# Three attentions of a decoder kernel: two sublayers joined into one stream of eight batches, their constants set up and the mixture's results added beside the first batch

## The chip, the cores and the metric

The kernel runs on one core of one Trainium2 chip. The metric is the time of one execution in microseconds (us) as the device measures it; three executions are shown below, and the median stands for them. One execution was profiled, and all rows come from it. In the rows PE is TensorE (PEld its weight loads), DVE is VectorE, ACT is ScalarE, POOL is GpSimd, and SP is SyncE, which here does nothing but wait and issue DMAs. SPq, ACTq and DVEq are the queues of instructions of those engines.

## The reference

The reference is a decoder of four layers with three sublayers each, 12 in all, numbered 0 to 11. The input `x` is 4 batches of 512 rows of 256 numbers (fp32). Every sublayer normalises `x` and adds its result to it:

```python
x = x + _L2_attn_ref(_layernorm(x, axis=-1), L2_attn_w_attn, ...)            # sublayer 6, causal
x = x + _L2_xattn_ref(_layernorm(x, axis=-1), ctx_1024, L2_xattn_Wq, ...)    # sublayer 7, keys and values from ctx_1024
x = x + _L2_ffn_ref(_layernorm(x, axis=-1), ...)                             # sublayer 8, top 2 of 8 experts
x = x + _L3_attn_ref(_layernorm(x, axis=-1), L3_attn_W_qkv, ...)             # sublayer 9, causal
```

Sublayers 4, 6, 7 and 9 are attentions with 16 heads of 16 numbers over 512 positions: `softmax(q k^T * scale) v`, then a projection and a bias. Sublayer 4 attends to a normalised context with a padding mask, 7 to the plain context, 6 and 9 to `x` itself under a causal mask. The scale is 1/4 in sublayers 4, 7 and 9; in 6 it stands behind the softmax. Sublayers 5 and 8 are mixtures of 8 experts, of which each row uses two.

## The kernel before

`x` stays in SBUF for the whole program. The 12 sublayers run one after the other: each is a function that returns one program for each engine, and the engines run these programs in order. They meet at semaphores alone. The semaphore `e.x_done` counts finished batches, and `e.x_free(layer, 0)` is the wait for the end of the sublayer before.

**The attentions 4, 6, 7 and 9** are `turned_attention`. For one batch the work is 64 pairs of (head, block of 128 positions), taken two at a time as `i = 0, 2, ..., 62`. For each two, `maxima_pair` (PE, line 766, with 775 for the causal mask) forms scores with queries along the partitions, and `maximum` (DVE, line 945) takes their row maxima. Later `turned_pair` (PE, lines 791 and 800) forms the same scores the other way round, with the maximum already subtracted, ACT takes the Exp (line 878), and `values` (PE, line 811) multiplies by the values. The maxima run 24 pairs ahead (`LEAD`), so the last 24 places of a pass over one batch do the first 24 maxima of the next batch. Here a pass means one value of the loop variable `b`; pass -1 only prepares batch 0, and pass 4 only finishes batch 3.

Beside these pairs stand jobs, each at a fixed place of the pass (table `NEXT` for the next batch, `LAST` for the batch before): x0, x1 transpose the normalised rows (line 717), q0, q1, k0, k1 project queries and keys (lines 724 and 729), v0, v1 the values (line 733), m0 to m3 turn the maxima into rows (line 738), t, o and y finish the output (lines 742, 745 and 749). All jobs share one PSUM bank, so a job's matmuls start only after the copy of the job before. q and k are split into a high and a low part, and SP moves them with `stack(b, m)` (lines 1059 to 1062) into `turn_qs` and `turn_ks`: 12 DMAs of 128 KB and two small ones (14 in all) for half of the heads. The maxima of a batch wait for its first stack. The maxima rows go by two small DMAs of ACT's queue (line 867), for which `turned_pair` waits.

**The start of such a sublayer.** Once `x_free` comes, POOL copies the weights of q and k into another order, times the scale (lines 980, 981), and sets constants (lines 984 to 992). SP loads the next sublayer's weights (line 3124) and then sets constant rows of `turn_qs` and `turn_ks` by six DMAs (`rows`, line 1067) and two bias columns by two more (lines 1074, 1076). PE and ACT wait for all of this, DVE for POOL's part.

**The mixtures 5 and 8** are `sorted_mixture`. POOL scatters the last expert results to DRAM (line 2186). SP then loads them back batch by batch (line 2218), in two pairs of buffers, and DVE adds them to `x` (line 2158), which ends the sublayer.

Of the kernel before, what the change touches and what calls it, by code (L numbers as in the profile page):

```python
# [590 lines left out]
def turned_attention(nc, e, layer, use, w, cfg):  # L591
# [2718 lines left out]
```

## Time and profile before

| what | value |
|---|---|
| time, median of three executions | 4884.64 us |
| lowest and highest of the three | 4880.9 and 4888.7 us |
| time of the profiled execution | 4887.67 us |
| its span, first to last instruction | 4885.4 us |
| PE busy, share of the span | 3805.6 us, 78% |
| DVE busy | 2605.8 us, 53% |
| ACT busy | 1938.7 us, 40% |
| POOL busy | 1072.3 us, 22% |
| granted TensorE clock, mean | 0.858 |

A busy share is a mean over 12 sublayers with different limits. The span is read from the first instruction to the last, and the profiled time lies 2.3 us above it. A granted clock of 1.0 is 2.4 GHz and 0.5 is 1.2 GHz.

### The profile page before, as it was taken

How to read it: one execution, taken by the hardware profiler on the slowest of the kernel's cores; microseconds unless marked ns; L12 is line 12 of the kernel's file. 1: busy time of each engine (PE TensorE's matmuls, PEld its weight loads, DVE VectorE, ACT ScalarE, POOL GpSimd, SP SyncE). 2: the span in 40 equal slices, each digit the busy share in tenths (PEclk: the TensorE clock that was granted, in tenths of full speed). 3: DMA queues.
4: the chain of work that ended last, by engine and by line, in shares of the span. 5: the costliest groups of instructions: out<-in, count | busy, mean ns of one | idle time of the engine just before them, and what ended most of it. 6: DMA issues, size and time to landing. Idle time of an engine off the chain costs nothing.

```text
span 4885.4 us, 52023 instructions
## 1 busy us (share of the span) xinstructions
PE 3805.6 (78%) x16600; PEld 2031.1 (42%) x16600; DVE 2605.8 (53%) x4814; ACT 1938.7 (40%) x2994; POOL 1072.3 (22%) x1078
## 2 busy tenths in 40 slices
PE   6888888887557999976786965884887965986775
PEld 3444444444323444432335643562335633652324
DVE  5868787883333555545653222543653223536775
ACT  5768575871212454433450212441560212432220
POOL 5656565650000000012201320000001320002111
PEclk9989898899657999987896986997996987988986
DMA  2000000001000000013323123323423133320000
GB/s 84 1 1 0 1 0 0 0 0 54 11 0 14 1 0 0 1 15 51 49 28 140 46 83 40 47 32 47 59 28 142 46 82 42 41 41 18 9 0 17
DMA packets 87455, 155.38 MB, mean 32 GB/s; under 512 B 12608, under 2 KB 48256, under 8 KB 86208
## 3 DMA queue, kind: packets, MB, share of 16 engines
q1 hardware_dynamic: 79232, 131.74, 13.6%
q0 software_dynamic: 7488, 20.46, 1.3%
q8 instruction: 102, 1.67, 0.2%
q14 instruction: 121, 0.99, 0.1%
q10 hardware_dynamic: 512, 0.53, 0.0%
HBM read 78.16 MB, written 16.52 MB: 19 GB/s over the span
## 4 chain that ended last, share of the span: by engine, by line
PE 61%; DVE 16%; issue 6%; DMA 4%; DVEq 4%; ACT 3%; SPq 2%; POOL 1%; POOLq 1%; ACTq 0%
PE ps L1928 6%; PE ps L386 5%; PE ps L1164 4%; PE ps L1174 3%; PE ps L811 3%; PE ps L1946 3%; PE ps L766 2%; PE ps L375 2%; PE ps L791 2%; SPq L1059 2%; DVE turn_negm L945 2%; PE ps L362 2%; DMA turn_qs<-turn_mrow 2%; PE ps L724 1%; DVEq L1310 1%
## 5 line engine op out<-in xcount | busy, mean ns | idle before, releaser
L945 DVE TENSOR_REDUCE turn_negm<-ps 128x2 f32<-128x1024 f32 (+3 forms) x512 | 515.7, 1019 | 351.0 <-PE ps L775 174.9
L878 ACT ACTIVATE turn_pt<-ps 128x1024 f32<-128x1024 f32 (+3 forms) x512 | 435.7, 865 | 484.4 <-PE ps L800 219.2
L1174 PE MATMUL ps<-dist_wt,dist_vp 128*128 128x512 f32 x512 | 275.0, 690 | 84.0 <-DVE ctx_seq L1314 84.0
L93 POOL TENSOR_TENSOR vareps<-mv,epsilon 128x4 f32<-128x4 f32 x56 | 12.0, 214 | 1460.5 <-DVE mv L66 1459.6
L766 PE MATMUL ps<-turn_ks,turn_qs 64*128 64x512 f32 (+3 forms) x1024 | 242.3, 474 | 104.4 <-DMA turn_ks<-zeros 57.2
L791 PE MATMUL ps<-turn_qs,turn_ks 64*128 64x512 f32 (+3 forms) x1024 | 225.2, 440 | 114.9 <-DMA turn_qs<-turn_mrow 72.8
L1928 PE MATMUL ps<-mix_wgu,mix_xt 128*128 x624 | 298.7, 602 | 2.0 <-DVE mix_xt L2128 2.0
L1164 PE MATMUL ps<-dist_qa,dist_ka 128*128 128x512 f32 x512 | 280.0, 679 | 15.1 <-DVE dist_x L1291 14.6
L445 ACT ACTIVATE att_p<-att_sd,att_negm 128x512 f32<-128x512 f32 x256 | 185.0, 723 | 236.2 <-DVE att_negm L519 235.5
L386 PE MATMUL ps<-att_pt,att_vp 128*32 128x512 f32 x512 | 266.1, 604 | 0.0
L811 PE MATMUL ps<-turn_pt,turn_vp 128*32 128x512 f32 (+3 forms) x2048 | 252.7, 568 | 4.5 <-ACT turn_pt L878 2.2
L516 DVE CUSTOM_DVE_ANT_0 att_sd<-ps,decay 128x512 f32<-128x512 f32 x256 | 176.2, 688 | 143.9 <-PE ps L362 141.9
L1291 DVE TENSOR_SCALAR dist_x<-ps,dist_k 128x512 f32<-128x512 f32 x256 | 190.2, 750 | 94.2 <-PE ps L1164 79.6
L766 PEld LDWEIGHTS ps<-turn_ks,turn_qs 64*128 64x128 f32 x1024 | 103.3, 200 | 303.2 <-issue 125.2
L1298 DVE RECIPROCAL dist_wt<-dist_x 128x512 f32<-128x512 f32 x64 | 214.2, 3347 | 1.2 <-PE ps L1174 0.3
L1174 PEld LDWEIGHTS ps<-dist_wt,dist_vp 128*128 128x128 f32 x512 | 110.1, 224 | 214.4 <-issue 212.3
L717 PE MATMUL ps<-consts,xn 128*128 128x128 f32 x128 | 29.4, 372 | 204.5 <-DVE xn L74 172.9
L791 PEld LDWEIGHTS ps<-turn_qs,turn_ks 64*128 64x128 f32 x1024 | 105.9, 205 | 172.3 <-DMA turn_qs<-turn_mrow 80.2
L1367 POOL TENSOR_TENSOR dist_x<-dist_x,dist_wt 128x512 f32<-128x512 f32 x128 | 165.9, 1296 | 47.1 <-ACT dist_wt L1240 38.8
L1371 POOL TENSOR_TENSOR dist_wt<-dist_x,dist_wt 128x512 f32<-128x512 f32 x128 | 169.9, 1328 | 20.7 <-issue 2.7
L1226 ACT ACTIVATE dist_x<-dist_x 128x512 f32<-128x512 f32 x256 | 144.5, 620 | 70.5 <-DVE dist_x L1291 69.8
L1229 ACT ACTIVATE dist_x<-dist_x,eps 128x512 f32<-128x512 f32 x256 | 163.8, 710 | 4.4
(511 smaller groups left out, 7602.7 us busy)
## 6 DMA issues: line engine op xcount, KB each, us to landing
turn_qs<-ks SPq DMA_DIRECT2D x192, 128.0 KB
turn_ks<-turn_k_hi SPq DMA_DIRECT2D x128, 128.0 KB
mix_wgu<-in_gu SPq DMA_DIRECT2D x32, 512.0 KB, 9.6
turn_ks<-turn_k_lo SPq DMA_DIRECT2D x64, 128.0 KB
mix_wd<-in_d SPq DMA_DIRECT2D x16, 512.0 KB, 9.7
ctx_seq<-in_ctx_t SPq DMA_DIRECT2D x12, 512.0 KB, 4.0
weights_early<-in_w SPq DMA_DIRECT2D x1, 5772.0 KB, 22.0
weights_early<-in_w SPq DMA_DIRECT2D x1, 4354.0 KB, 13.8
```

The lines of the kernel that those rows point to most:

```text
L386: nc.tensor.matmul(e.ps[BLK * j:BLK * (j + 1), PVB[g % 2], lo:S], a.vp[:, c, h, :], a.pt[:, c, lo:S], start=(c == 0), stop=(c == T - 1), s ...
L445: nc.scalar.activation(a.p[:, h % 3, t, 0:width(t)], src, ACT.Exp, bias=a.negm[:, h % 2, t:t + 1])\
L766: last = nc.tensor.matmul(e.ps[:, banks[s], 0:width(t)], a.qs[r, at_slot, place_of_g, j // 2, t * P:(t + 1) * P], a.ks[r, at_slot, place_o ...
L791: last = nc.tensor.matmul(e.ps[:, banks[s], first(c):S], a.ks[r, at_slot, place_of_g, j // 2, c * P:(c + 1) * P], a.qs[r, at_slot, place_o ...
L811: last = nc.tensor.matmul(e.ps[BLK * j:BLK * (j + 1), VALUE, first(c):S], a.vp[:, b % 2, c, GROUP * g + j, :], a.pt[:, (b * CHUNKS + k) % ...
L878: nc.scalar.activation(a.pt[:, (b * CHUNKS + k) % PT, j:j + 2, first(c):S], e.ps[:, banks:banks + 2, first(c):S], ACT.Exp).then_inc(a.s_us ...
L945: nc.vector.tensor_reduce(a.negm[:, g % 2, t, j // 2:j // 2 + 3:2], e.ps[:, banks:banks + 2, 0:width(t)], AX, ALU.max, negate=True)\
L1164: nc.tensor.matmul(e.ps[:, RING[i % 2], :], m.ka[:, h % 2, c * P:(c + 1) * P], m.qa[:, h % 2, :], start=True, stop=True).then_inc(m.d_psum ...
L1174: nc.tensor.matmul(e.ps[:, NUM[h % 2], :], m.vp[:, h % VBUFS, c, :], m.wt[:, h % 3, c, :], start=(c == 0), stop=(c == C - 1)).then_inc(m.p ...
L1291: nc.vector.tensor_scalar(m.x[:, h % 3, c, :], e.ps[:, RING[i % 2], :], m.k2[:, h % 2, c:c + 1], 0.0, ALU.add, ALU.max)\
L1298: nc.vector.reciprocal(m.wt[:, h % 3, 0, :], m.x[:, h % 3, 0, :]).then_inc(m.w_dve.sem, 1)
L1928: last = nc.tensor.matmul(e.ps[:, (GATE, UP)[h][j % 2], :], m.xt[:, j % 2, k, :], m.wgu[:, bass.ds(expert[j], 1), k, h * F:(h + 1) * F].re ...
```

## The change

`turned_attention` takes a group of sublayers, (4), (6, 7) or (9), and runs their batches as one loop: sublayers 6 and 7 are batches 0 to 7, so batch 4 (the first of sublayer 7) is prepared in the pass of batch 3. Causal or not, weights, biases and scales are looked up by batch. The q and k weights of sublayer 7 are put into order by POOL in the pass of batch 3 (`permute`). In pass -1 the table `START` places q1, k1, v0 and v1 ahead of the first maxima. The scale moves from the q weights into the Exp. The bias columns of sublayers 6, 7 and 9 are loaded once, in sublayer 0; for sublayer 4, which has none, they go. The `rows` DMAs move from SP's queue to ACT's, once for each group, and for a group behind a mixture ACT and POOL wait for the mixture's last matmuls (and POOL for its scatters), no longer for the end of the mixture. The mixture itself adds only batch 0; batches 1 to 3 are added by DVE inside pass -1 of the attention (`tail`), and the second pair of result buffers lies in `decay`. SP loads the weights of the following sublayer behind the mixture's last results, and for the group (6, 7) the first context too. The 14th DMA of a stack goes where there is no padding. At the end of a pass -1 PE waits for the constants only in front of the first maxima.

```diff
-def turned_attention(nc, e, layer, use, w, cfg):
+def turned_attention(nc, e, group, use, ws, cfgs, no):
...
+    NB = B * len(group)
...
         NEXT = {4: "x0", 8: "x1", 20: "q0", 24: "k0", 40: "q1", 44: "k1", 48: "v0", 52: "v1"}
+        START = {4: "x0", 8: "x1", 20: "q0", 24: "k0", 28: "q1", 32: "k1", 34: "v0", 36: "v1"}
...
+    def enter(eng, b):
+
+        if (b + 1) % B == 0 and b + 1 < NB:
+            eng.wait_ge(*e.loaded[layer_of(b + 1)])
...
+    def vacated(eng):
+
+        eng.wait_ge(*(cfg["vacated"] or e.x_free(group[0], 0)))
...
     def pe(pe):
-        pe.wait_ge(*e.loaded[layer])
-        pe.wait_ge(a.prepared, use + 1)
-        if causal:
-            pe.wait_ge(a.masks_made, cfg["causals"] + 1)
-        pe.wait_ge(a.rows_set, (6 + 2) * 16 * (use + 1))
...
+                if m == 0 and b % B == 0:
+                    pe.wait_ge(a.prepared, cfg["prepared"] + (3 if b else 1))
...
+                if (b, i) == (-1, UNITS - LEAD):
+                    pe.wait_ge(a.prepared, cfg["prepared"] + 2)
+                    pe.wait_ge(a.rows_set, BIAS_LOADS + 6 * 16 * (no + 1))
...
     def act(act):
-        act.wait_ge(*e.loaded[layer])
-        act.wait_ge(a.prepared, use + 1)
-        act.wait_ge(a.rows_set, (6 + 2) * 16 * (use + 1))
-        if causal:
+        def rows(x, row, n, of):
+            for r in (row, 64 + row):
+                act.dma_start(x[r:r + n, :, :, :, :].bitcast(F32), of[0:n, :].rearrange("p (o n) -> p o n", o=1).to_broadcast([n, 24, D])).then_inc(a.rows_set, 16)
+
+        vacated(act)
+        act.wait_ge(a.rows_set, BIAS_LOADS + 6 * 16 * no)
+        rows(a.ks, 32, 1, e.units)
+        rows(a.qs, 33, 15, e.units)
+        rows(a.ks, 33, 15, e.zeros)
+        act.wait_ge(a.prepared, cfg["prepared"] + 2)
+        if any_causal:
...
-            nc.scalar.activation(a.pt[:, (b * CHUNKS + k) % PT, j:j + 2, first(c):S], e.ps[:, banks:banks + 2, first(c):S], ACT.Exp).then_inc(a.s_used.sem, 1)
+            nc.scalar.activation(a.pt[:, (b * CHUNKS + k) % PT, j:j + 2, first(b, c):S], e.ps[:, banks:banks + 2, first(b, c):S], ACT.Exp,
+                                 scale=cfgs[b // B]["q_scale"]).then_inc(a.s_used.sem, 1)
...
+                if tail and b == -1 and i in (4, 8, 36):
+                    tail(v, (4, 8, 36).index(i) + 1)
...
+        def permute(b):
+
+            enter(g, b)
+            if b >= 0:
+                g.wait_ge(*job_done(b, "k1"))
...
+        vacated(g)
+        for scattered in cfg["scattered"]:
+            g.wait_ge(*scattered)
+        permute(-1)
...
-            sp.dma_start(a.ks[33:98:64, to, :, :, :].bitcast(F32),
-                         a.padbias[0:2, :].bitcast(F32).rearrange("p (o n) -> p o n", o=1).to_broadcast([2, 4, S]) if padded else zeros).then_inc(landed, 16)
-
-        def rows(x, row, n, of):
...
+        if len(group) > 1:
+            e.load_context(sp, group[1], 0)
+        sp.wait_ge(a.rows_set, BIAS_LOADS + 6 * 16 * (no + 1))
+        for b in range(-1, NB):
+            if b + 1 < NB:
                 stack(b + 1, 0)
+                if b == B:
+                    e.load_weights(sp, group[1] + 1)
                 stack(b + 1, 1)
...
+    def combine(v, b):
+
+        v.wait_ge(*m.back_loaded[b % 2].at(use, 32 * (b // 2 + 1)))
...
+        combine(v, 0)
...
+        def load_weights(sp, layer):
+
+            if layer < layers or layer - 1 in ctx_use:
+                sp.wait_ge(*e.x_free(layer - 1, 0))
...
+                load_weights(sp, layer + 1)
```

Three places show how the order of instructions moves. The first is SP's queue between the end of sublayer 5 and the first stack of sublayer 6 (`mix_y_dram` holds the expert results; the line numbers after the change are those of the changed file). Before:

```order
L2218 DMA xn<-mix_y_dram 128x4x256
L2218 DMA xnt<-mix_y_dram 128x4x256
L3124 DMA weights_odd<-in_w 128x2564
L1067 DMA turn_qs<-units 15x24x256 x2
L1067 DMA turn_ks<-units 1x24x256 x2
L1067 DMA turn_ks<-zeros 15x24x256 x2
L1074 DMA turn_bias<-in_w 128x1x2 x2
L1059 DMA turn_qs<-ks 16x4x512 x3
```

And now:

```order
L2253 DMA ctx_tok<-mix_y_dram 128x4x256
L2253 DMA ctx_seq<-mix_y_dram 128x4x256
L2253 DMA decay<-mix_y_dram 128x4x256 x2
L3148 DMA weights_odd<-in_w 128x2564
L3124 DMA ctx_seq<-in_ctx_t 128x2x512
L1097 DMA turn_qs<-ks 16x4x512 x3
```

The constant rows and the biases have left this queue, and between the weights and the first stack stands the context of sublayer 7.

The second place is DVE from the end of sublayer 5 to the first maxima of sublayer 6 (`SCALAR_TENSOR_TENSOR x` adds one of two expert results of a batch, `turn_negm` takes the maxima, `ks` and `turn_k_lo` are the low parts of q and k). Before:

```order
L2158 SCALAR_TENSOR_TENSOR x<-xn,mix_wt,x 128x256 x4
L2158 SCALAR_TENSOR_TENSOR x<-xnt,mix_wt,x 128x256 x4
L63 BN_STATS stats<-x 128x6 x4
L66 BN_AGGR mv<-stats 128x2 x4
L74 TENSOR_SCALAR xn<-x,mv,rstd 128x256 x4
L912 SCALAR_TENSOR_TENSOR ks<-ps,turn_bias,ks 128x512
L912 SCALAR_TENSOR_TENSOR turn_k_lo<-ps,turn_bias,turn_k_hi 128x512
L945 TENSOR_REDUCE turn_negm<-ps 128x2
L912 SCALAR_TENSOR_TENSOR ks<-ps,turn_bias,ks 128x512
```

And now:

```order
L1898 SCALAR_TENSOR_TENSOR x<-ctx_tok,pair_weights,x 128x256 x4
L1898 SCALAR_TENSOR_TENSOR x<-ctx_seq,pair_weights,x 128x256 x4
L63 BN_STATS stats<-x 128x6 x4
L66 BN_AGGR mv<-stats 128x2 x4
L74 TENSOR_SCALAR xn<-x,mv,rstd 128x256 x4
L1898 SCALAR_TENSOR_TENSOR x<-decay,pair_weights,x 128x256 x8
L938 SCALAR_TENSOR_TENSOR ks<-ps,row_biases,ks 128x512
L938 SCALAR_TENSOR_TENSOR turn_k_lo<-ps,row_biases,turn_k_hi 128x512
L945 TENSOR_TENSOR turn_vp<-ps,weights_later 128x16x16 x2
L1898 SCALAR_TENSOR_TENSOR x<-decay,pair_weights,x 128x256 x8
L945 TENSOR_TENSOR turn_vp<-ps,weights_later 128x16x16 x2
L971 TENSOR_REDUCE turn_negm<-ps 128x2 x13
```

The normalisation of batch 0 now stands ahead of three quarters of the additions, the last addition stands between the two value jobs, and all projections stand ahead of the first maxima.

The third place is SP's queue where sublayer 6 gives over to sublayer 7 (`turn_qs<-zeros` ends a stack). Before:

```order
L1061 DMA turn_qs<-zeros 2x8x256
L1062 DMA turn_ks<-zeros 2x8x256
L3084 DMA ctx_seq<-in_ctx_t 128x2x512
L3124 DMA weights_later<-in_w 128x16
L1067 DMA turn_qs<-units 15x24x256 x2
L1067 DMA turn_ks<-units 1x24x256 x2
L1067 DMA turn_ks<-zeros 15x24x256 x2
L1074 DMA turn_bias<-in_w 128x1x2 x2
L1059 DMA turn_qs<-ks 16x4x512 x3
```

And now:

```order
L1099 DMA turn_qs<-zeros 2x8x256
L1097 DMA turn_qs<-ks 16x4x512 x3
L1097 DMA turn_ks<-turn_k_hi 16x4x512 x2
L1097 DMA turn_ks<-turn_k_lo 16x4x512
L1097 DMA turn_qs<-ks 16x4x512 x3
L1097 DMA turn_ks<-turn_k_hi 16x4x512 x2
L1097 DMA turn_ks<-turn_k_lo 16x4x512
L1099 DMA turn_qs<-zeros 2x8x256
L3124 DMA ctx_seq<-in_ctx_t 128x2x512
```

The stacks of batch 4 follow those of batch 3 directly; the context that comes next is that of batch 5.

## Rows read from the trace of the kernel before

**Rows 1.** The page: shares of the chain of work that ended last, by engine

```profile
PE 61%; DVE 16%; issue 6%; DMA 4%; DVEq 4%; ACT 3%; SPq 2%; POOL 1%; POOLq 1%; ACTq 0%
```

**Rows 2.** Timeline of ACT (start, duration, engine, line): first Exp of five passes

```profile
3161.14 1.02 ACT L878 ACTIVATE turn_pt<-ps 128x1024 f32<-128x1024 f32 x1 [1.17 <-PE ps L800]
3236.08 1.02 ACT L878 ACTIVATE turn_pt<-ps 128x1024 f32<-128x1024 f32 x1 [3.38 <-PE ps L800]
...
3389.51 1.94 ACT L878 ACTIVATE turn_pt<-ps 128x1024 f32<-128x1024 f32 x2 [9.59 <-PE ps L791]
...
3461.18 1.02 ACT L878 ACTIVATE turn_pt<-ps 128x1024 f32<-128x1024 f32 x1 [0.26 <-PE ps L791]
...
3535.93 1.02 ACT L878 ACTIVATE turn_pt<-ps 128x1024 f32<-128x1024 f32 x1 [0.35 <-PE ps L791]
```

**Rows 3.** Timeline of all engines, end of sublayer 5 to first maxima of 6

```profile
2903.05 1.67 DVE L2158 SCALAR_TENSOR_TENSOR x<-ctx_seq,mix_wt,x 128x256 f32<-128x256 f32 x4
...
2917.68 0.35 SPq L3124 DMA_DIRECT2D weights_odd<-in_w  x1
...
2949.18 1.41 DVE L63 BATCH_NORM_STATS2 stats<-x 128x6 f32<-128x256 f32 x4 [31.56 <-POOLq L993]
...
2954.01 1.09 PE L717 MATMUL ps<-consts,xn 128*128 128x128 f32 x4 [61.46 <-DVE xn L74]
...
2962.90 3.73 PE L729 MATMUL ps<-xnt,turn_wqk 128*128 128x512 f32 x4 [1.56 <-DVE ks L912]
...
2968.56 1.95 SPq L1059 DMA_DIRECT2D turn_qs<-ks  x3
...
2983.78 0.47 PE L766 MATMUL ps<-turn_ks,turn_qs 64*128 64x128 f32 x2 [17.14 <-DMA turn_ks<-zeros]
...
3002.29 0.60 PE L738 MATMUL ps<-consts,turn_negm 128*64 128x128 f32 x4 [0.80 <-DVE turn_negm L945]
```

**Rows 4.** Timeline of PE: first turned pair of sublayer 6

```profile
3010.71 0.80 PE L791 MATMUL ps<-turn_qs,turn_ks 64*128 64x512 f32 x2 [6.58 <-DMA turn_qs<-turn_mrow]
```

**Rows 5.** Timeline of PE, later: a turned pair, a key projection at full clock

```profile
3277.49 0.50 PE L791 MATMUL ps<-turn_qs,turn_ks 64*128 64x512 f32 x2 [1.57 <-DMA turn_qs<-turn_mrow]
...
3368.10 1.98 PE L729 MATMUL ps<-ctx_seq,turn_wqk 128*128 128x512 f32 x4 [0.90 <-DVE ks L912]
```

**Rows 6.** Windows: engines' busy time, granted clock, DMA share, GB/s

```profile
2896.00:2905.00 9.00, 0.00 (x0) 0.00 (x0) 3.41 (x9) 0.00 (x0) 0.00 (x0) 0.50 0.69 233
...
2918.00:2938.00 20.00, 0.00 (x0) 0.00 (x0) 0.00 (x0) 0.00 (x0) 2.76 (x2) 0.50 0.81 141
2970.00:2982.00 12.00, 0.00 (x0) 0.00 (x0) 0.00 (x0) 0.00 (x0) 0.00 (x0) 0.50 1.03 129
```

**Rows 7.** Timeline, end of sublayer 8 to first turned pair of 9

```profile
3998.60 1.67 DVE L2158 SCALAR_TENSOR_TENSOR x<-ctx_seq,mix_wt,x 128x256 f32<-128x256 f32 x4
...
4103.40 0.80 PE L791 MATMUL ps<-turn_qs,turn_ks 64*128 64x512 f32 x2 [6.16 <-DMA turn_qs<-turn_mrow]
```

**Rows 8.** Timeline, start of sublayer 4

```profile
2172.72 1.48 DVE L63 BATCH_NORM_STATS2 stats<-x 128x6 f32<-128x256 f32 x4 [5.64 <-POOLq L993]
...
2186.41 1.38 DVE L74 TENSOR_SCALAR ctx_tok<-ctx_tok,mv,rstd 128x256 f32<-128x256 f32 x4 [1.89 <-POOL rstd L95]
...
2188.67 1.09 PE L717 MATMUL ps<-consts,xn 128*128 128x128 f32 x4 [22.32 <-DMA turn_bias<-zeros]
...
2192.70 1.12 PE L721 MATMUL ps<-consts,ctx_tok 128*128 128x128 f32 x4 [0.87 <-ACT xnt L845]
...
2223.30 1.65 PE L766 MATMUL ps<-turn_ks,turn_qs 64*128 64x512 f32 x6 [18.22 <-DMA turn_ks<-turn_padbias]
...
2247.72 0.80 PE L791 MATMUL ps<-turn_qs,turn_ks 64*128 64x512 f32 x2 [7.84 <-DMA turn_qs<-turn_mrow]
```

**Rows 9.** Groups by line and shape (ACT): Exp without and with a scale

```profile
L2318 ACT ACTIVATE mlstm_dt<-mlstm_diag 128x128 f32<-128x128 f32 x128 | 38.4, 305 | 107.6 <-DVE mlstm_diag L2366 76.4 <-DVE mlstm_ct L2376 31.2
...
L878 ACT ACTIVATE turn_pt<-ps 128x256 f32<-128x256 f32 x64 | 23.1, 384 | 41.6 <-issue 23.4 <-PE ps L800 14.7 <-PE ps L811 2.6
```

More of the change, by code:

```diff
@@ L614, in turned_attention @@
     qk = [NEXT[i] for i in sorted(NEXT) if NEXT[i][0] in "qk"]
+    coming = lambda b: START if b < 0 else NEXT
     MAXIMA = {10: 1, 26: 2, 42: 3, 58: 4}
     order = []
-    for b in range(-1, B + 1):
+    for b in range(-1, NB + 1):
         for i in range(0, UNITS, 2):
@@ L684, in stacked @@
         half = (use * B + b) * 2 + m
-        return a.stacked[half % SLOTS], 14 * 16 * (half // SLOTS + 1)
+        return a.stacked[half % SLOTS], 16 * sum(e.stack_size(h) for h in range(half % SLOTS, half + 1, SLOTS))
     def hi_ready(b, name):
@@ L790, in turned_pair @@
                 r = slice(64 * s, 64 * (s + 1))
-                last = nc.tensor.matmul(e.ps[:, banks[s], first(c):S], a.ks[r, at_slot, place_of_g, j // 2, c * P:(c + 1) * P],
-                                        a.qs[r, at_slot, place_of_g, j // 2, first(c):S],
-                                        start=True, stop=not causal)
-            if not causal:
+                last = nc.tensor.matmul(e.ps[:, banks[s], first(b, c):S], a.ks[r, at_slot, place_of_g, j // 2, c * P:(c + 1) * P],
+                                        a.qs[r, at_slot, place_of_g, j // 2, first(b, c):S],
+                                        start=True, stop=not causal(b))
+            if not causal(b):
                 last.then_inc(a.s_psum.sem, 1)
-            if causal:
+            if causal(b):
                 for u in range(2):
@@ L852, in job_act @@
                     act.wait_ge(*stacked(b - 1, m))
-                nc.scalar.activation(hi[:, m, :], job, ACT.Identity, bias=bias_of(side == "k")[:, m:m + 1]).then_inc(a.hi_ready, 1)
+                nc.scalar.activation(hi[:, m, :], job, ACT.Identity, bias=bias_of(b, side)[:, m:m + 1]).then_inc(a.hi_ready, 1)
             elif kind == "q":
@@ L857, in job_act @@
                     act.wait_ge(*at(a.split, b, 0))
-                nc.scalar.activation(a.whole[:, m, :], job, ACT.Identity, bias=bias_of(0)[:, m:m + 1]).then_inc(a.job_done, 1)
+                nc.scalar.copy(a.whole[:, m, :], job).then_inc(a.job_done, 1)
             elif kind == "m":
@@ L884, in copy_quad @@
             nc.scalar.copy(a.ot[:, g, :], e.ps[:, VALUE, :]).then_inc(a.o_copied.sem, 1)
-        for b in range(-1, B + 1):
+        for b in range(-1, NB + 1):
+            enter(act, b)
             for i in range(0, UNITS, 2):
-                if 0 <= b < B:
+                if 0 <= b < NB:
                     weights(b, i)
@@ L1025, in pads @@
             g.drain().then_inc(a.keep_ready, 1)
-        for b in range(-1, B):
-            if b + 1 < B:
+        for b in range(-1, NB):
+            if b >= 0 and (b + 1) % B == 0 and b + 1 < NB:
+                permute(b)
+            if b + 1 < NB:
                 norms_pool(b + 1)
@@ L3169, in _ @@
             for prog in progs:
-                prog["dve"](v)
+                if "dve" in prog:
+                    prog["dve"](v)
+            if "tail" in progs[-1]:
+                for b in range(1, B):
+                    progs[-1]["tail"](v, b)
         @block.tensor
```

230 lines of the change are left out of this document (121 added, 109 removed).

## Prediction

> **What bounds the kernel now.** I read the page's chain of work first. PE holds 61% of it and DVE 16%, so this is a chain that passes between engines and not one busy engine [rows 1]; what the change is worth must be read at the places it touches. Then I read the timeline there. Inside an attention the passes are even: the first Exps of sublayer 6's batches 2 and 3 lie 74.9 us apart, those of sublayer 7's batches 1 and 2 74.8 us [rows 2]. Between the two sublayers it is different: from the first Exp of the last batch of 6 to the first Exp of batch 0 of 7 pass 153.4 us (3236.08 to 3389.51). There the pipeline runs empty and is filled again. Behind a mixture the engines stand still as well: batch 0 of sublayer 5's result is complete at 2904.7 (2903.05 + 1.67), but DVE starts to normalise it at 2949.18 and PE starts at 2954.01, after 61.46 us of idleness [rows 3]. The first turned pair comes at 3010.71 [rows 4], 106.0 us behind that result. Sublayer 9 repeats it: 4000.3 to 4103.40, 103.1 us [rows 7]. Sublayer 4 starts without a mixture, but its first transposes wait for the bias DMA until 2188.67 [rows 8].
>
> **Term A, the join of 6 and 7.** From the first Exp of sublayer 6's batch 3 to that of sublayer 7's batch 1 (3236.08 to 3461.18) the trace has 225.1 us, and in the stream these are two passes. At 74.5 each they take 149.0, so 76.1 are saved. The empty stretch hid nothing but setting up: the constants are already in place for the group, the reordering of the weights by POOL has most of a pass to itself (from k1 of batch 3 to q0 of batch 4), and the context and weights of 7 are requested at the start of 6. If that cover were gone, PE would wait at q0. No row shows a pass with causal Exps and, in its last 24 places, full maxima; the nearest are the causal and the full passes, both near 74.8. Bounds: 65, if the mixed passes take 80 each, and 82, if they are as short as sublayer 7's first, 71.7 (3389.51 to 3461.18).
>
> **Term B, the handover from mixture 5 to sublayer 6**, counted from the complete result of batch 0. Normalising until PE's first transposes takes 4.8 (2949.18 to 2954.01), and x0, x1, q0 and k0 until SP may stack 14.5 (to 2968.56) [rows 3]. The stack does not go out then: in SP's queue it stands behind the weights of sublayer 7, whose wait ends only when batch 3 of the mixture has been added, and DVE adds that behind the job v0. So q1, k1 and v0 come onto the path. A k job took 5.5 from its matmuls to its last copy at half clock, 3.73 of it matmul [rows 3]; at full clock the same matmuls took 1.98 [rows 5]. Two such jobs and a shorter v0 are 10.5 to 16; I take 13, since the clock rose at the end of k0 before. The addition is two times 1.67 [rows 3], 3.5 with its hand-over. So far 35.8. Then SP sends 1282 KB of weights and 512 KB of context ahead of the stack. The result loads ran at 233 GB/s with the DMA engines busy 0.69 of the time [rows 6]: 1.84 MB need 7.9 at that rate and 5.4 at full share, and I take 6.5. The stack itself took 15.2 from issue to first maxima (2968.56 to 2983.78), with the engines full (1.03) [rows 3, 6]: a queue of bytes, so what stands ahead adds to it. Sum 57.5 to the first maxima.
>
> From there the maxima rows were ready 18.5 later (3002.29) and the first turned pair came another 8.4 later, 6.58 of them waiting for a DMA of a few KB behind the second stack [rows 3, 4]. Now q1 to v1 are done already, and the second stack follows the first at once, so it has landed by then: the same wait was 1.57 where nothing was queued [rows 5]. Taking the four projections (11.5 of matmul at the clocks seen) out of 18.5 and 5.0 out of 8.4 leaves 10.4; with PE at half clock for all ten pairs I reckon up to 16. I take 14, nearer the upper end because the clock stood at 0.50 while the stack landed [rows 6].
>
> Against this stands one new cost. The six fills of constant rows now start at the mixture's last matmul, beside the loads of the results. Before, fills and weights filled 20 us at 0.81 [rows 6], 16 us of all engines, of which the weights are about 4 (1.28 MB at 338 GB/s, the 233 of [rows 6] at full share): the fills are 12. They delay batch 0's result by nothing, if the loads slip through, or by up to 12; I take 6. ACT is held while it issues them, but has nothing else to do until x0. POOL's sets, which held the statistics until 2949.18 [rows 3], now start at the same moment as the fills and end ahead of the statistics.
>
> Sum: 35.8 + 6.5 + 15.2 + 14 + 6 = 77.5 against 106.0: 28.5 saved. Bounds 17 and 41.
>
> **Term C, mixture 8 to sublayer 9**: the same without a context and with 1.04 MB of weights (3.7): 74.7 against 103.1, 28.4 saved, with the same bounds.
>
> The two handovers rest on how two queues share the DMA engines. The row shows that a tiny transfer on ACT's queue waits 6.58 beside a stack on SP's and 1.57 alone [rows 4, 5]: the other queue's backlog counts. The Trainium skill, "DMA: Bandwidth & Descriptors", section "Queues, rings and completion order", says that each DMA engine goes round between the queues that have work, one packet of descriptors at a time; by that the fills and the loads would take turns all the way, the delay would be nearer 12 than 6, and the sum would be 4752 where the rows' middle gives 4740.
>
> **Term D, the start of sublayer 4.** DVE's statistics waited 5.64 for POOL's sets (to 2172.72) [rows 8]; now they run beside them, which makes the norm chain 2.0 earlier, the length of the statistics with their aggregation. The transposes no longer wait for the bias DMA: c0 follows the context's normalisation, 2187.8 before (2186.41 + 1.38), 2185.8 now, against 2192.70: 6.8 saved. From the maxima (2223.30) to the first turned pair (2247.72) there were 24.4 with 7.84 waiting for the same small DMA; without a stack beside it 6.3 go. The projections leave this stretch but may end 1 to 2 behind the landing of the stack, which I set against each other. 13 saved, bounds 8 and 16.
>
> **Term E.** In sublayers 6, 7 and 9 a stack has 13 DMAs instead of 14. Where the landing is waited for (17.14 ended by that 14th DMA [rows 3]) it comes a little earlier: below 0.6 each, ten such waits at most; 1.5, bounds 0 and 5. The bias loads in sublayer 0 lie ahead of weights that nobody needs for many hundred us: 0. The scale in the Exp: a 128-wide Exp with a constant scale took 305 ns, a 256-wide one without 384 [rows 9]: 0.
>
> Sum: 76.1 + 28.5 + 28.4 + 13 + 1.5 = 147.5. The profiled execution took 4887.7, so 4740.2 by its own time; it lies 3.0 above the median of the runs, hence **4737 us**.
>
> **Rivals.** (1) The fills and batch 0's result loads share the engines to the end, so the delay is 12 and not 6 at each handover: 4749. For it speaks the 6.58 wait of a DMA beside another queue's stack [rows 4], against it that the fills start some us ahead of the loads. It is also what that section's rule would do here. (2) The mixed passes of the join drag, since twelve full maxima stand among causal Exps and DVE waits on PE's order: A is 65 and the time 4748; against it, causal and full passes last the same [rows 2]. (3) The join does not overlap, because something of sublayer 7 that its q0 or k0 waits for comes late: A is gone, 4813. Against it: all of it is requested 70 us or more before. (4) Slower than before: the scale makes each Exp of sublayers 4, 7 and 9 longer. These are 384, on ACT, which PE waits for; 147.5 / 384 = 0.38 us on each of 1.02 us [rows 2] would eat the whole gain (384 is 3 sublayers by 4 batches by 32 Exps), and beyond that the kernel is slower; at 0.45 it takes 4910. The 305 ns row speaks against any of it.
>
> **Chances.** Forecast 0.62 (its own range 4715 to 4758, from the bounds of B and C, which move together), rival 1 0.19, rival 2 0.12, rival 3 0.04, rival 4 0.03. All bounds at once would give 4700 to 4779; the range of 8 in 10 is 4712 to 4764 and leaves out rivals 3 and 4. A difference of 0.2%, some 10 us, is about what a measurement of this kernel can tell from none: faster 0.96, same 0.01, slower 0.03.
>
> **What would show it.** Right: first Exps some 74 us apart straight through from 6 to 7; the first transposes of sublayer 6 about 5 us behind batch 0's result; the context and weight DMAs directly ahead of the first stack, issued behind the third late addition; the first turned pair some 72 us behind batch 0's result; small DMA waits near 2 us. Wrong: a pass above 80 at the join, result loads that last 15 us or more, a long wait of the first maxima, or Exps above 1.1 us.

## The result and the profile after

The changed kernel takes 4756.52 us (median of four executions, 4751.22 to 4762.16) against 4886.67 (four, 4880.9 to 4894.42): ratio 0.9732, 95% interval 0.9717 to 0.9747. That is 130 us less. The forecast was 4737, 19.5 too low, with a range that holds the result. The profiled execution took 4753.68 with a span of 4751.7, 133.7 below the span before; the terms are judged by that.

The chain of work (page), which answers to [rows 1], is still one that passes between engines:

```profile
PE 57%; DVE 16%; issue 11%; DVEq 4%; DMA 4%; ACT 3%; SPq 1%; POOL 1%; POOLq 1%; ACTq 0%
```

The timeline of ACT answers to [rows 2]: the first Exp of sublayer 6's batch 3, then of sublayer 7's batches 0 to 3, with start, duration, engine and line.

```profile
3190.87 1.97 ACT L904 ACTIVATE turn_pt<-ps 128x1024 f32<-128x1024 f32 x2 [1.38 <-PE ps L813]
...
3267.73 1.02 ACT L904 ACTIVATE turn_pt<-ps 128x1024 f32<-128x1024 f32 x1 [1.18 <-PE ps L804]
...
3345.45 1.02 ACT L904 ACTIVATE turn_pt<-ps 128x1024 f32<-128x1024 f32 x1 [0.20 <-PE ps L804]
...
3424.11 1.02 ACT L904 ACTIVATE turn_pt<-ps 128x1024 f32<-128x1024 f32 x1 [0.46 <-PE ps L804]
...
3502.29 1.02 ACT L904 ACTIVATE turn_pt<-ps 128x1024 f32<-128x1024 f32 x1 [0.17 <-PE ps L804]
```

The empty stretch is gone: from 3190.87 to 3345.45 pass 154.6 instead of 225.1. But the spacing is 76.9, 77.7, 78.7 and 78.2, where [rows 2] have 71.7 to 74.9. An Exp still takes 1.02. So the passes of sublayer 7 themselves became longer, and nothing in the prediction says so.

The timeline of all engines from mixture 5 to sublayer 6 answers to [rows 3, 4]:

```profile
2881.92 0.38 SPq L2253 DMA_DIRECT2D ctx_tok<-mix_y_dram  x1
...
2899.29 1.67 DVE L1898 SCALAR_TENSOR_TENSOR x<-ctx_tok,pair_weights,x 128x256 f32<-128x256 f32 x4 [21.60 <-DMA ctx_seq<-mix_y_dram]
2901.04 1.67 DVE L1898 SCALAR_TENSOR_TENSOR x<-ctx_seq,pair_weights,x 128x256 f32<-128x256 f32 x4
...
2907.65 1.09 PE L728 MATMUL ps<-consts,xn 128*128 128x128 f32 x4 [30.43 <-DVE xn L74]
...
2935.22 0.34 SPq L3148 DMA_DIRECT2D weights_odd<-in_w  x1
...
2936.14 1.94 SPq L1097 DMA_DIRECT2D turn_qs<-ks  x3
...
2954.54 0.47 PE L779 MATMUL ps<-turn_ks,turn_qs 64*128 64x128 f32 x2 [20.65 <-DMA turn_qs<-zeros]
...
2962.38 1.03 PE L751 MATMUL ps<-consts,turn_negm 128*64 128x128 f32 x4 [0.32 <-DVE turn_negm L971]
...
2966.49 0.80 PE L804 MATMUL ps<-turn_qs,turn_ks 64*128 64x512 f32 x2 [0.86 <-DMA turn_qs<-turn_mrow]
```

Read it from batch 0's complete result, 2902.71: PE transposes 4.9 later, the stack is issued at 33.4, the first maxima come at 51.8, the first turned pair at 63.8; before, it came at 106.0. The wait for the small DMA of the maxima rows fell from 6.58 to 0.86. The price stands at the top: the result loads are issued at 2881.92 and DVE adds at 2899.29, 17.4 later. In the trace before that took 5.6:

```profile
2895.74 0.38 SPq L2218 DMA_DIRECT2D ctx_tok<-mix_y_dram  x1
...
2901.31 1.67 DVE L2158 SCALAR_TENSOR_TENSOR x<-ctx_tok,mix_wt,x 128x256 f32<-128x256 f32 x4 [8.30 <-DMA ctx_seq<-mix_y_dram]
```

Sublayer 9 ([rows 7]) and the start of sublayer 4 ([rows 8]), timelines of the changed kernel:

```profile
3901.07 1.67 DVE L1898 SCALAR_TENSOR_TENSOR x<-ctx_seq,pair_weights,x 128x256 f32<-128x256 f32 x4
...
3964.48 0.80 PE L804 MATMUL ps<-turn_qs,turn_ks 64*128 64x512 f32 x2 [0.86 <-DMA turn_qs<-turn_mrow]
```

```profile
2186.88 1.09 PE L732 MATMUL ps<-consts,ctx_tok 128*128 128x128 f32 x4 [1.88 <-DVE ctx_tok L74]
...
2217.33 1.65 PE L779 MATMUL ps<-turn_ks,turn_qs 64*128 64x512 f32 x6 [9.26 <-DMA turn_ks<-turn_padbias]
...
2233.08 0.79 PE L804 MATMUL ps<-turn_qs,turn_ks 64*128 64x512 f32 x2 [2.59 <-DVE turn_negm L971]
```

Sublayer 9's first turned pair comes 61.7 after batch 0's result instead of 103.1; sublayer 4's comes 14.6 earlier, although the sublayers ahead of it ended 1.9 later in this execution.

**Where sublayer 7 lost.** Windows of one pass, of the changed kernel and then of the one before (columns: stretch, its length, busy time of PE, PEld, DVE, ACT and POOL, granted clock, DMA share, GB/s):

```profile
3345.45:3350.80 5.35, 2.79 (x16) 0.76 (x16) 5.09 (x12) 3.35 (x4) 2.53 (x4) 1.00 0.01 2
3350.80:3357.60 6.80, 4.93 (x20) 2.12 (x20) 4.09 (x5) 1.91 (x3) 1.58 (x3) 0.50 0.00 0
3357.60:3385.00 27.40, 24.73 (x140) 9.82 (x138) 19.40 (x23) 16.68 (x20) 0.00 (x0) 1.00 0.20 28
3385.00:3391.80 6.80, 6.32 (x18) 3.51 (x22) 1.71 (x2) 1.64 (x2) 0.00 (x0) 0.50 1.10 120
```

```profile
3543.30:3546.70 3.40, 3.40 (x16) 0.90 (x13) 1.92 (x2) 1.61 (x2) 2.42 (x4) 0.50 0.00 0
3546.70:3610.54 63.84, 58.43 (x326) 24.92 (x322) 41.70 (x47) 36.61 (x43) 0.00 (x0) 1.00 0.40 52
```

The rest of the first pass, to 3424.11, is at 1.00 again. After the change the clock stands at 0.50 (1.2 GHz) for two stretches of 6.8 in the passes of sublayer 7's batches 1 and 2; before, for one of 3.4. What stands there in the changed kernel:

```profile
3349.46 2.92 POOL L1073 TENSOR_TENSOR x<-x,weights_odd 128x256 f32<-128x256 f32 x4
...
3349.52 3.01 DVE L74 TENSOR_SCALAR xn<-x,mv,rstd 128x256 f32<-128x256 f32 x4
...
3352.67 1.08 PE L728 MATMUL ps<-consts,xn 128*128 128x128 f32 x4 [2.69 <-DVE xn L74]
...
3385.48 0.80 PE L804 MATMUL ps<-turn_qs,turn_ks 64*128 64x512 f32 x2 [2.62 <-DMA turn_qs<-turn_mrow]
```

PE pauses 2.7 for the normalised rows and 2.6 for a row of maxima, and each low stretch begins in one of these pauses. The trace before has the same pauses (2.9 and 2.5), and the second left the clock alone.

Sublayer 9 lost 4.0, and not by the clock alone. These lines of PE's waits (in all, times, longest) are of the second pass of sublayer 9, before and after the change:

```profile
PE ps L791 <- DMA turn_qs<-turn_mrow: 1.9, 2, 1.6
```

```profile
PE ps L804 <- DMA turn_qs<-turn_mrow: 3.3, 2, 2.9
```

That pass takes 75.1 where it took 73.4, although the clock stands at 0.50 for 10.2 us of it in both traces. PE waits 1.4 longer for the rows of maxima; why these DMAs come later is not shown. The experiments start from the clock in sublayer 7.

| from the spans and first Exps | forecast saved | measured saved |
|---|---|---|
| A, last pass of 6 and first of 7 | 76.1 | 70.5 |
| B, mixture 5 to first Exp of 6 | 28.5 | 29.2 |
| C, mixture 8 to first Exp of 9 | 28.4 | 29.2 |
| D, start of 4 | 13 | 16.6 |
| E, 13-DMA stacks, Exp scale, biases | 1.5 | not seen by itself |
| next two passes of 7, passes of 9 | 0 | -7.5 and -4.0 |
| all else | 0 | -0.3 |

### The profile page after: what moved, and what is told of

Its sections match the earlier page's. It is cut to its first block, busy times and chain, and to the rows that moved or that the text cites. A ratio compares the mean times of both kernels' runs of the same rounds, so it can differ in the third digit from the quotient of the medians.

```text
span 4751.7 us, 52012 instructions
## 1 busy us (share of the span) xinstructions
PE 3795.7 (80%) x16600; PEld 2030.4 (43%) x16600; DVE 2614.2 (55%) x4814; ACT 1938.6 (41%) x2994; POOL 1065.5 (22%) x1073
## 4 chain that ended last, share of the span: by engine, by line
PE 57%; DVE 16%; issue 11%; DVEq 4%; DMA 4%; ACT 3%; SPq 1%; POOL 1%; POOLq 1%; ACTq 0%
PE ps L1972 6%; PE ps L1195 5%; PE ps L1205 4%; PE ps L824 4%; PE ps L1990 3%; PE ps L386 3%; PE ps L779 3%; PE ps L804 2%; DVE turn_negm L971 2%; PE ps L762 2%; DMA turn_qs<-turn_mrow 2%; DVEq L1341 1%; DVEq L1335 1%; DVE xn L74 1%; PE ps L742 1%
## 5 line engine op out<-in xcount | busy, mean ns | idle before, releaser
L1195 PE MATMUL ps<-dist_qa,dist_ka 128*128 128x512 f32 x512 | 282.0, 684 | 14.6 <-DVE dist_x L1322 14.1
L1402 POOL TENSOR_TENSOR dist_wt<-dist_x,dist_wt 128x512 f32<-128x512 f32 x128 | 169.9, 1328 | 20.7 <-issue 2.7
L2185 DVE COPY mix_out<-ps 128x256 f32<-128x256 f32 x78 | 33.1, 424 | 242.6 <-PE ps L1990 242.6
## 6 DMA issues: line engine op xcount, KB each, us to landing
weights_early<-in_w SPq DMA_DIRECT2D x1, 4354.0 KB, 13.8
```

The lines of the kernel that those rows point to most:

```text
L1195: nc.tensor.matmul(e.ps[:, RING[i % 2], :], m.ka[:, h % 2, c * P:(c + 1) * P], m.qa[:, h % 2, :], start=True, stop=True).then_inc(m.d_psum ...
```

## The experiments

Each was timed in turn with the kernel before on the same chip, where that took 4894 to 4895; so ratios are compared. 0.001 is 4.9 us. The changed kernel has 0.9732. It was timed only once, beside a kernel before of 4886.67, so every difference of ratios below shares the error of this one ratio (0.0015, some 7 us). The medians as they stand give smaller gains (e3 34 us, e6 31, e10 26, e7 21, e11 107), and so do the spans of the profiled executions (31, 28, 30, 16 and 103).

| run | median us | ratio, 95% interval |
|---|---|---|
| e1 join undone | 4801.97 | 0.9812, 0.9797 to 0.9827 |
| e2 fills later | 4750.78 | 0.9709, 0.9694 to 0.9725 |
| e3 stack free | 4722.22 | 0.9647, 0.9634 to 0.9660 |
| e4 x0 later | 4790.44 | 0.9786, 0.9772 to 0.9800 |
| e5 constants by engines | 4759.34 | 0.9722, 0.9704 to 0.9741 |
| e6 busy pauses | 4725.87 | 0.9657, 0.9642 to 0.9671 |
| e7 bias after | 4735.94 | 0.9672, 0.9656 to 0.9687 |
| e8 e3, e5 and e7 | 4702.76 | 0.9615, 0.9600 to 0.9631 |
| e9 start as running passes | 4758.26 | 0.9716, 0.9690 to 0.9741 |
| e10 constants early | 4730.03 | 0.9662, 0.9641 to 0.9683 |
| e11 e3, e10, e7 and e6 | 4649.50 | 0.9498, 0.9477 to 0.9519 |

**e1, the join undone alone.**

```diff
-GROUPS = {4: (4,), 6: (6, 7), 9: (9,)}
+GROUPS = {4: (4,), 6: (6,), 7: (7,), 9: (9,)}
```

> Sublayers 6 and 7 are two groups of four batches again; all else as in the changed kernel. In the changed kernel the way from the first Exp of sublayer 6's batch 3 to that of sublayer 7's batch 1 takes 154.6 us against 225.1 before, and the later passes of sublayer 7 take 77.7 to 78.7 against 74.7. Theory (the joined stream itself brings a worse pattern of the granted clock into the passes): the passes of sublayer 7 fall back to 72 to 75, the way across the join is 225 less what a quicker start of sublayer 7 gives (some 10 to 17, as sublayer 4's start gained 16.7), so 4756 + 55 - 9 = about 4802. Rival (another part of the change makes the passes of sublayer 7 longer, the scale in the Exp, the tables or the 13-DMA stacks): the passes stay at 78 and the time is about 4811.

First Exps of sublayer 7's batches 0 to 2 (timeline of ACT):

```profile
3323.84 1.02 ACT L904 ACTIVATE turn_pt<-ps 128x1024 f32<-128x1024 f32 x1 [3.71 <-PE ps L804]
...
3399.48 1.02 ACT L904 ACTIVATE turn_pt<-ps 128x1024 f32<-128x1024 f32 x1 [0.18 <-PE ps L804]
...
3475.00 1.02 ACT L904 ACTIVATE turn_pt<-ps 128x1024 f32<-128x1024 f32 x1 [0.76 <-PE ps L804]
```

```profile
3399.48:3475.00 75.52, 65.26 (x354) 27.07 (x354) 51.42 (x63) 41.86 (x49) 4.11 (x6) 0.98 0.39 50
```

The passes are back at 75.6 and 75.5, and the window of the second has a mean clock of 0.98, with the scale, the tables and the stacks of the change still in place, so none of these makes them long. The join is worth 39 us in ratio (0.0080) and 49 between the profiled executions.

**e4, the pause moved.** A first attempt at the clock.

```diff
-        NEXT = {4: "x0", 8: "x1", 20: "q0", ...
+        NEXT = {8: "x0", 10: "x1", 20: "q0", ...
```

> In the table of the running passes x0 moves from place 4 to 8 and x1 from 8 to 10, behind m1; the start keeps its table. In the changed kernel PE waits 2.9 us for the normalised rows in each such pass, about 5 us after its first Exp, and the granted clock falls there to 0.5 for 6.8 us, and once more behind a second wait of 2.6 us in the middle of the pass. Theory (the pauses bring the clock down, and that is what made the passes of sublayers 7 and 9 longer than before): one of the two low stretches goes, the passes of the joined stream fall from 78 to 72 to 75; some 3 to 6 us in each of about 9 passes, so 4756 - 35 = 4721, bounds 4702 and 4738. Rival (the order of work on ACT or DVE sets the pass, and the clock does not matter): 4751 to 4760, passes of 78.

```profile
3453.71 0.80 PE L804 MATMUL ps<-turn_qs,turn_ks 64*128 64x512 f32 x2 [3.72 <-DVE turn_negm L971]
```

This missed: 26 us slower than the changed kernel. PE no longer waits for x0, but the next turned pair waits 3.7 for the same DVE, which is busy with the normalisation either way. The pause had been moved, not removed, and it became longer. The passes of sublayer 7 stayed in sum as long as they were; the loss lies in the causal passes of sublayers 6 and 9, about 20 us in each. In one causal pass the windows show the clock at 0.50 for 30.7:

```profile
3131.60:3162.30 30.70, 28.55 (x156) 18.18 (x158) 10.67 (x18) 8.16 (x13) 0.14 (x1) 0.50 0.01 1
```

**e6, work in the pauses.** The direct test: the pauses stay, but PE is kept busy in them.

```diff
+                if m == 0 and b >= 1 and not twice:
+                    for t in range(16):
+                        nc.tensor.transpose(job[:, t % T * P:(t % T + 1) * P], e.ident[:], e.ident[:])
                 pe.wait_ge(e.xn_ready, n0 + b * norms + 1)
...
-            if i % 16 == 0:
-                pe.wait_ge(*a.m_moved.at(use * B + b, 32 * (g + 1)))
...
+            if i == 32 and not twice:
+                for t in range(16):
+                    nc.tensor.transpose(e.ps[:, banks[0], t % T * P:(t % T + 1) * P], e.ident[:], e.ident[:])
+            if i % 16 == 0:
+                pe.wait_ge(*a.m_moved.at(use * B + b, 32 * (g + 1)))
```

So that the transposes stand ahead of it, the wait for the rows of maxima (`m_moved`) moves down a few lines.

> PE does 16 transposes that nobody uses ahead of x0 and 16 ahead of the turned pair of place 32, in each running pass of sublayers 6, 7 and 9: work that is put where it stands idle for 2.9 and 2.6 us. Moving x0 had not removed the first pause, since PE then waited for DVE at the next turned pair instead. Theory (the pauses bring the granted clock to 0.5, and that makes the passes of sublayer 7 77.7 to 78.7 long where they were 74.7): the low stretches go, the passes fall to 73 to 75; 4756 - 30 = 4726, bounds 4715 and 4740. Rival (the clock falls for another reason, as the work itself, and the added work comes on top where the clock is low): passes of 78 to 81, 4756 to 4780.

Windows of the passes of sublayer 7's batches 1 and 2:

```profile
3325.37:3399.31 73.94, 67.64 (x386) 30.15 (x384) 51.28 (x63) 41.87 (x49) 4.14 (x6) 1.00 0.40 51
3399.31:3472.20 72.89, 67.30 (x386) 30.05 (x384) 50.12 (x63) 41.66 (x48) 6.94 (x10) 1.00 0.37 45
```

32 matmuls more per pass (386 for 354), and each pass is 5 us shorter: the clock stays at 1.00. The rival is out. The way across the join, 3179.81 to 3325.37, takes 145.6. Causal passes gain too, 75.7 and 75.5 going to 70.5 and 70.7 in sublayer 6; those had low stretches before the change as well. Sublayer 7's passes, too, end up shorter than the 74.6 and 74.7 of the kernel before.

**e7, why the first pause is there.**

```diff
-                g.wait_ge(e.xn_ready, n0 + b * norms + 1)
+                g.wait_ge(e.xn_ready, n0 + (b + (b + 1 < NB and not twice)) * norms + 1)
```

> In sublayers 6, 7 and 9 POOL adds the output bias to the rows of the running batch only when DVE has normalised the next batch. In the changed kernel (and before it) DVE's normalisation of four tiles takes 3.0 us in a running pass, while POOL adds the bias in the same 3 us, and 1.38 at the start, where POOL is idle. Theory (two engines at once on these tiles slow each other): the normalisation takes 1.4, PE's first pause falls from 2.9 to about 1.3, and 1.6 are saved in each of some 10 passes, more where the clock then stays up: 4756 - 16 = 4740, bounds 4710 and 4744. Rival (the normalisation is slow in a pass for another reason, or the pause is ended by something else): 4752 to 4760.

```profile
3413.89 1.38 DVE L74 TENSOR_SCALAR xn<-x,mv,rstd 128x256 f32<-128x256 f32 x4 [0.30 <-POOL rstd L95]
3415.19 2.56 DVE L971 TENSOR_REDUCE turn_negm<-ps 128x2 f32<-128x1024 f32 x2
...
3415.36 5.54 POOL L1073 TENSOR_TENSOR x<-x,weights_odd 128x256 f32<-128x256 f32 x8 [1.50 <-DVE xn L74]
...
3415.42 0.63 PE L728 MATMUL ps<-consts,xn 128*128 128x128 f32 x4 [1.28 <-DVE xn L74]
```

The normalisation takes 1.38 instead of 3.01, the pause 1.28 instead of 2.69, and 29 us are saved by ratio (0.0060), 16 between the profiled executions. The passes from sublayer 6's batch 1 to sublayer 7's batch 2 became 1.2 to 5.0 shorter, most of them by more than 1.6, since low stretches went as well. Against that the first pass of sublayer 9 became 7.9 longer (77.6 for 69.6): the clock stands at 0.50 for 54.6 us around its start, where it was 37.5. DVE's maxima, which read PSUM, hardly suffer beside POOL (1.28 each, against 1.21 to 1.23). The Trainium skill, "GPSIMD Engine Reference", section "Specifications", says that GpSimd shares its way into SBUF with VectorE and collides with DVE instructions that use two ports or two inputs from there. The 3.01 against 1.38 agrees with such a collision; which of the two cases it is, no run shows.

**e2, e5 and e10, the constant rows.** e2 holds them back until batch 0's results have landed:

```diff
         vacated(act)
+        if cfg["landed"]:
+            act.wait_ge(*cfg["landed"])
```

> ACT issues the six fills of constant rows only when the two result loads of batch 0 have landed. In the changed kernel these loads take 17.4 us from their issue to the first addition behind mixture 5, against 5.6 before. Theory (the fills beside them cost 11.8 at each of two handovers, and nothing needs the fills for another 50 us): the additions start 11 to 12 earlier, a little of which is lost as ACT is late for x0; 4756 - 21 = 4735, bounds 4731 and 4742. Rival (the loads are slow because of something else, the scatters before them or batch 1's loads behind them): loads still take 15 or more, time 4756. Second rival (the fills then come into the stack's way): first maxima no earlier, time 4750 to 4760.

```profile
2888.17 0.38 SPq L2255 DMA_DIRECT2D ctx_tok<-mix_y_dram  x1
...
2893.93 1.67 DVE L1900 SCALAR_TENSOR_TENSOR x<-ctx_tok,pair_weights,x 128x256 f32<-128x256 f32 x4 [8.51 <-DMA ctx_seq<-mix_y_dram]
...
2908.05 1.11 PE L728 MATMUL ps<-consts,xn 128*128 128x128 f32 x4 [3.88 <-ACT xnt L875]
...
2914.52 1.67 DVE L1900 SCALAR_TENSOR_TENSOR x<-ctx_tok,pair_weights,x 128x256 f32<-128x256 f32 x4 [8.26 <-DMA ctx_seq<-mix_y_dram]
...
2918.86 3.78 PE L742 MATMUL ps<-xnt,turn_wqk 128*128 128x512 f32 x4 [5.24 <-DVE ks L940]
```

The loads take 5.8 again, so the fills' price was 11.6. Yet the time, 4750.78, missed the forecast of 4731 to 4742, and only 2.9 and 2.7 are left of the price at the first Exps: ACT comes late to its first copy (3.9), and batch 2's loads now share the engines with the fills, so DVE stands in batch 2's addition while q0 waits (5.2). The theory was right on the cost and wrong on what hides it.

e5 removes the packets: engines set the constants.

```diff
-        rows(a.qs, 33, 15, e.units)
-        rows(a.ks, 33, 15, e.zeros)
...
+                if (b, i) == (-1, 16 if norm_ctx else 0):
+                    vacated(v)
+                    nc.vector.memset(a.ks[:].bitcast(F32), 0.0)
...
+        nc.gpsimd.memset(a.qs[:].bitcast(F32), 1.0)
```

> Five of every six constant rows are no longer fetched by DMA: DVE sets all of the keys' tile to zero and POOL all of the queries' tile to one (the stacks overwrite the rest), and only the two rows of ones in the keys' tile remain as DMAs, 48 packets of 1 KB in place of 1488. Holding the fills back had brought the result loads from 17.4 to 5.8 us, but then they met the loads of batch 2 and ACT's first copies, and only 2.9 and 2.7 us were left of the 11.7 at the two handovers. Theory (the cost is the packets' time on the DMA engines, wherever they are put): the loads take about 6 and nothing comes back later, so 4756 - 23 = 4733, less up to 5 if POOL is late for sublayer 4's statistics: 4730 to 4742. Rival (a set of a tile takes so long on DVE or POOL that batch 0's addition waits for it): the loads take 6, but the addition starts 8 or more behind them; 4748 to 4758.

```profile
2912.15 5.18 DVE L995 MEMSET turn_ks<- 128x6144 f32 x1 [1.49 <-issue]
```

It gained nothing that the measurement can tell, and its forecast of 4730 to 4742 was missed. Two faults are its own: this set stood behind batch 0's addition and held the statistics, and in sublayer 4 ACT waited 38.2 for DVE's set ahead of its first copy (first Exp 2254.65, 20.7 later). A third loss was not foreseen: the first pass of sublayer 9 takes 79.2 where it took 69.6, with 58.0 us at a clock of 0.50 around its start in place of 37.5. e8 has the same faults and is read with that in mind:

> The free first stack, the constants set by DVE and POOL, and the bias added behind the normalisation, all three. Theory (three separate places, so the gains add): 4756 less 31 to 41 for the stack (by its trace and by its times), less 23 for the fills, less 16 for the bias: 4676 to 4686, bounds 4665 and 4710. Rival (the stack, now issued sooner, waits for the fills, or PE for the value jobs): 4715 or more.

It reaches 0.9615: less than e3 and e7 together (0.9587), as sublayer 4 lost 15. e10 mends both:

```diff
+        v.wait_ge(*m.o_psum.at(use, TILES))
+        nc.vector.memset(e.turn.ks[:].bitcast(F32), 0.0)
         combine(v, 0)
...
+            nc.scalar.copy(a.qs[:]..., e.units[:]....to_broadcast([P, 24, D]))
```

> As the run with constants set by engines, with the two faults that its trace shows mended: DVE's zeros (5.18 us) stood behind the addition of batch 0 and held the statistics, now they stand ahead of it, where DVE waits 21 us; ACT instead of POOL sets the queries' tile, at once behind the mixture's last matmuls; sublayer 4 keeps its DMAs. Theory: the result loads take 6 in place of 17.4, nothing else moves, and batch 0 is complete 11 to 12 earlier at two handovers: 4756 - 23 = 4733, bounds 4729 and 4742. Rival (POOL, whose sets end 16.6 us behind the last scatter in the changed kernel, is late with the statistics and takes 3 to 6 of it at each): 4739 to 4748.

34 us are gained (0.0070), 13.8 and 9.8 of them up to the first Exps of 6 and 9. The result loads of mixture 5 are issued at 2884.85 and DVE adds at 2890.71, 5.9 later. They are also issued 2.5 behind the last scatter, as before the change, where the changed kernel takes 3.95: the fills hold up the scatter as well. The rest of the gain was not expected. Windows of sublayer 7's batches 1 and 2:

```profile
3330.59:3405.88 75.29, 65.09 (x354) 27.19 (x352) 50.98 (x63) 41.86 (x49) 4.11 (x6) 0.98 0.39 50
3405.88:3480.70 74.82, 64.84 (x354) 26.93 (x352) 50.63 (x63) 41.86 (x48) 6.90 (x10) 0.98 0.36 44
```

These passes have the code of the changed kernel and the same pauses (2.9 and 2.6), yet one low stretch of 3.4, as before the change. So the code of these passes does not fix the pattern of the clock, and the join did not bring the bad one by what it computes. What the pattern hangs on is not shown: e2, e3 and e9 arrive at these passes at other moments too, and keep two stretches of 6.8.

**e3, the stack freed.**

```diff
-                sp.wait_ge(*e.x_free(layer - 1, 0))
+                sp.wait_ge(*(e.x_free(layer - 2, 3) if layer in (7, 10) else e.x_free(layer - 1, 0)))
```

> SP's load of the following weights (and of the context) waits for three added batches of the mixture and no longer for four. In the changed kernel the first stack of sublayer 6 is issued 14.2 us after k0's last copy, because it stands behind these loads and they behind the fourth addition. Theory: the loads go out beside the projections, the stack right behind k0, and the first maxima come 14 to 17 earlier at each of two handovers: 4756 - 31 = 4725, bounds 4722 and 4734. Rival (PE is then late with v1, or the clock stays low since the pause is shorter, so that the first turned pair gains nothing): 4750 to 4757.

```profile
2921.48 1.90 SPq L1097 DMA_DIRECT2D turn_qs<-ks  x3
...
2937.62 0.47 PE L779 MATMUL ps<-turn_ks,turn_qs 64*128 64x128 f32 x2 [4.23 <-DMA turn_qs<-zeros]
...
2950.51 0.79 PE L804 MATMUL ps<-turn_qs,turn_ks 64*128 64x512 f32 x2 [1.80 <-DMA turn_qs<-turn_mrow]
```

The stack takes 16.1 from issue to maxima with nothing ahead of it, 18.4 in the changed kernel: the weights and the context cost 2.3 as bytes. Counted from batch 0's result (2902.71, in e3 2902.21), the stack goes out at 33.4 and here at 19.3, so the wait for the last addition cost 14.2. e3 is 42 us faster in ratio; the trace shows 15.1 and 12.4 at the two first Exps.

**e9, the start's table undone** (`START = NEXT` in the attentions without a normalised context).

> The start of sublayers 6 and 9 uses the table of the running passes again: q1, k1, v0 and v1 stand among the first pairs instead of ahead of them. Theory of the prediction (the early projections cost time ahead of the stack and give more back behind it): the last addition now stands behind k0's low part, so the stack is issued about 10 earlier (near 2926 by the changed kernel's clock) and the first maxima with it, but from there to the first turned pair it takes 24 to 27, as before the change, where the changed kernel takes 11.9: 3 to 5 lost at each of two handovers, 4756 + 8 = 4764. Rival (with the stack as the limit the order of the projections is only a detour): 4738 to 4750, the first turned pair 4 or more earlier.

```profile
2971.18 0.80 PE L804 MATMUL ps<-turn_qs,turn_ks 64*128 64x512 f32 x2 [6.83 <-DMA turn_qs<-turn_mrow]
```

By time it can't be told from the changed kernel, where 8 us more were forecast. One trace, of the slowest of its four executions, shows a loss: first maxima at 2945.80, first turned pair 25.4 later, 69.1 after batch 0's result instead of 63.8, and the wait of 6.83 for the small DMA is back, beside a second stack that is still landing. Sublayer 6's first pass is 4.8 longer besides. At sublayer 9 it loses 1.2.

**e11, the version put together.**

> The free first stack, the constants by DVE and ACT as in the run beside it, the bias added behind the normalisation, and transposes nobody uses in the two pauses (8 in the first, now shorter one, 16 in the second). Theory: 31 to 41 from the stack, 23 from the constants and 36 to 45 from the passes, which come to 70 to 73 each: 4756 - 100 = 4656, bounds 4640 and 4680. Rival (the clock stays low longer at the start, as the pauses there are shorter, or a busy clock falls elsewhere): 4685 or more.

4649.5, ratio 0.9498: 114 us faster than the changed kernel in ratio, inside the forecast of 4640 to 4680. Its passes in sublayer 7 take 71.6 to 72.9.

## Why the prediction was right or wrong

The direction, the places and the order of the terms held; the sum of savings is 14 us above what the two profiled executions show (147.5 against 133.7). The other 6 of the 19.5 belong to no term: the profiled execution before lay 3.0 above its median, and the one after 2.8 below.

- **Term A failed in the step "at 74.5 each they take 149.0".** They took 154.6, and the two passes behind them, which the sum left alone, 78.7 and 78.2. With 4.0 in sublayer 9 that is 5.6 + 7.5 + 4.0 = 17.1, more than the whole miss; terms B to D gave 5.1 more than forecast. In sublayer 7 the clock is the cause: two low stretches of 6.8 a pass. e6 shows it by taking them away, e1 and e10 by passes of 75 without touching a pass. The 4.0 in sublayer 9 are not explained by it alone, as its second pass has as much low clock as before. The step took its 74.5 from the spacing in [rows 2], and nothing in the sum asks for the granted clock inside a pass; before the change the spacing in sublayer 7 held one low stretch of 3.4. What decides between the two patterns stays open: in e10 a change in the start of the sublayers alone was enough.
- **Rival 2** (drag by twelve full maxima among causal Exps) comes near in size: term A gave 70.5, between its 65 and the forecast's 76.1. But with the clock at 1.00, e6 has 72.7 and 72.9 for the same two passes, between its causal passes (70.5 and 70.7) and its full ones (72.9 and 73.9). So the mix does not drag, and the rival is refuted.
- **Terms B and C came out right through two errors.** The fills delay batch 0's result by 11.8 and 11.5, not 6: that is rival 1's mechanism, shown by e2 and e10, and result loads of 15 us or more were one of the prediction's own signs of being wrong. From the result on, the way took 63.8 where I had 71.5: the stack issued at 33.4 and not 35.8, landing 18.4 after and not 21.7, and 11.9 and not 14 to the first turned pair. By the rule of the Trainium skill that the prediction named ("DMA: Bandwidth & Descriptors", "Queues, rings and completion order") the delay was to be nearer 12, and the 11.8 and 11.5 agree.
- **The steps inside B:** that early projections pay (5.3 and 1.2 lost without them) rests on one trace of e9; its times do not show it. That weights and context ahead of the stack cost 6.5 as bytes is wrong (2.3, e3).
- **Term D** gave 16.6 for 13: 7.9 up to the maxima and 8.7 from there (6.8 and 6.3 forecast).
- **Term E:** the scale costs nothing, 1.02 an Exp as before, which ends rival 4. The stacks' 14th DMA was not tried by itself. Rival 3 did not happen.

## What to carry to other kernels

When a sum multiplies a pass by its length, look at the granted clock inside that pass: here pauses of 2.6 and 2.7 us went with half the clock, and work that nobody needs was cheaper than the pause. A setup that moves off one wait lands beside something else; ask which transfer it now shares the DMA engines with, and whether an idle engine can write the constants instead. A queue entry that waits on a late event holds all that stands behind it: give it the earliest event that is safe.

## What the runs showed of the hardware

- 16 unused transposes in each of two pauses made a pass 5 us shorter, the clock going from 0.91 to 1.00.
- 1488 packets of 1 KB on one queue delayed two loads on another by 11.8; DVE set one of the two tiles they fill (128x6144) in 5.18, and ACT the other in 5.31.
- DVE's normalisation of four tiles took 1.38 alone and 3.01 beside POOL's addition of a bias.
